# Graph attention on one core: prefix sums stored per tile, tile carries added by a second gather, spread rows fetched through memory

**Profile.** One profiled execution on the slowest core, in us unless ns is written; L12 is line 12 of the kernel. 1 busy time (PEld: TensorE's weight loads), 2 busy tenths in 40 slices (PEclk: granted clock), 3 DMA queues, 4 the chain that ended last, 5 costly groups with the idle time before them and its releaser, 6 DMA issues.

```text
span 2359.0 us, 32149 instructions
## 1 busy us (share of the span) xinstructions
PE 2160.9 (92%) x9456; PEld 1619.9 (69%) x9456; DVE 1400.0 (59%) x2799; ACT 1343.1 (57%) x2172; POOL 606.8 (26%) x799
## 2 busy tenths in 40 slices
PE   4779999898999999999999999999999998999865
PEld 3548677685867768686776858677685867768554
DVE  5327465574756657475665847557584755747455
ACT  1345575646556564656656565665656666465643
POOL 1131403224041331404133140413314041331400
PEclk6889999999999999999999999999999999999987
DMA  4261534525254362525436152543615354261521
GB/s 156 92 204 51 185 122 146 180 95 184 92 177 147 127 198 85 179 98 183 147 124 201 69 181 106 183 152 114 205 69 180 110 174 165 103 214 59 182 72 45
DMA packets 210684, 327.61 MB, mean 139 GB/s; under 512 B 35603, under 2 KB 118291, under 8 KB 210581
## 3 DMA queue, kind: packets, MB, share of 16 engines
q1 hardware_dynamic: 177812, 225.69, 29.3%
q0 software_dynamic: 32768, 100.88, 12.7%
HBM read 175.31 MB, written 151.20 MB: 138 GB/s over the span
## 4 chain that ended last, share of the span: by engine, by line
PE 75%; DMA 12%; issue 4%; DVE 4%; ACT 3%; SPq 1%; POOL 1%; POOLq 0%; ACTq 0%; DVEq 0%
PE ps L713 12%; PE ps L640 10%; PE ps L645 8%; PE ps L662 7%; PE ps L619 5%; PE ps L621 5%; PE ps L620 5%; PE ps L673 4%; DMA got<-sums,split_i 3%; DMA resid<-act_rows 3%; PE ps L703 3%; PE ps L653 2%; DMA sums<-s_out 2%; DMA out_dram<-y 2%; PE ps L582 2%
## 5 line engine op out<-in xcount | busy, mean ns | idle before, releaser
L713 PE MATMUL ps<-h,p 128*128 128x259 f32 x2048 | 463.5, 384 | 6.9 <-ACT p L844 5.0
L713 PEld LDWEIGHTS ps<-h,p 128*128 128x128 f32 x2048 | 389.5, 191 | 84.6 <-issue 23.9
L490 POOL DMA_INDIRECT sorted_rows<-hrow,rank_i x128 | 154.5, 1207 | 939.0 <-DVE rank_i L989 815.7
L1059 DVE SCALAR_TENSOR_TENSOR p<-alpha,key_rest,beta 128x512 f32<-128x512 f32 x256 | 189.0, 749 | 249.5 <-PE ps L713 212.4
L640 PE MATMUL ps<-h_sorted,steps 128*128 128x512 f32 x512 | 253.8, 605 | 13.1 <-POOL steps L508 13.0
L796 ACT ACTIVATE s_out<-ps 128x512 f32<-128x512 f32 x256 | 152.0, 594 | 162.3 <-PE ps L645 153.8
L662 PE MATMUL ps<-post,w_sb 128*128 128x256 f32 x1024 | 234.0, 382 | 1.3 <-DVE post L1019 1.3
L662 PEld LDWEIGHTS ps<-post,w_sb 128*128 128x128 f32 x1024 | 194.9, 191 | 31.4 <-DVE post L1019 4.6
L645 PE MATMUL ps<-s_out,ident 128*128 128x512 f32 x448 | 215.6, 592 | 0.0
L508 POOL TENSOR_SCALAR steps<-tri,e_key 128x128 f32<-128x128 f32 x256 | 110.0, 437 | 400.2 <-PE ps L640 211.5
L619 PE MATMUL ps<-wf_hi,act_hi 128*128 128x512 f32 x512 | 205.9, 402 | 0.0
(11 more groups left out here) (144 smaller groups left out, 3784.0 us busy)
## 6 DMA issues: line engine op xcount, KB each, us to landing
sums<-s_out SPq DMA_DIRECT2D x256, 256.0 KB, 3.1
h_sorted<-sorted_rows SPq DMA_DIRECT2D x64, 513.0 KB, 5.7
act_rows<-act_f SPq DMA_DIRECT2D x128, 256.0 KB, 2.0
resid<-act_rows SPq DMA_DIRECT2D x64, 512.0 KB, 5.7
x_in<-x_dram SPq DMA_DIRECT2D x32, 512.0 KB, 5.2
y<-x_dram SPq DMA_DIRECT2D x32, 512.0 KB, 4.4
out_dram<-y SPq DMA_DIRECT2D x32, 512.0 KB, 5.6
adj_in<-adj_dram SPq DMA_DIRECT2D x8, 512.0 KB, 3.3
```

Of the source, the lines that this page charges most:

```text
L713: last = pe.matmul(ps[:, q, 0:H2 + 1], p[:, n % RING, block_of(q)], h2[:, j, 0:H2 + 1], start=(j == 0), stop=(j == NT - 1))
L1059: dve.scalar_tensor_tensor(p[:, n % RING, :], alpha[:, nodes(h)], key_rest[:, j:j + 1], beta[:, nodes(h)], ALU.add, ALU.max).then_inc(p_to ...
```

**Old kernel.**

| what | value |
|---|---|
| median time | 2351.88 us |
| profiled execution, own time | 2360.72 us |
| its span | 2359.0 us |
| TensorE matmul busy | 2160.9 us, 92% |
| VectorE busy | 1400.0 us, 59% |
| ScalarE busy | 1343.1 us, 57% |
| GpSimd busy | 606.8 us, 26% |
| moved by DMA | 327.61 MB, 139 GB/s in the mean |
| mean granted TensorE clock | 0.948 |

**Task.**

```python
def _gat(inp, adj_mask, W, a):
    h = jnp.matmul(inp, W)
    f1 = jnp.matmul(h, a[:F_, 0]); f2 = jnp.matmul(h, a[F_:, 0])
    e = jax.nn.leaky_relu(f1[:, :, None] + f2[:, None, :], 0.2)
    if adj_mask is not None:
        e = jnp.where(adj_mask[None, :, :] > 0, e, NEG_INF)
    att = jax.nn.softmax(e, axis=2)
    return jax.nn.elu(jnp.einsum('bij,bjf->bif', att, h))

out = jax.nn.relu(x @ mlp1_w + mlp1_b);  residual = out          # x: (16, 1024, 256)
out = jax.nn.elu(_gat(out, None, W_fc, a_fc)) + residual          # 512 features
out = jax.nn.relu(out @ mlp2_w + mlp2_b);  residual = out
out = jax.nn.relu(jax.nn.elu(_gat(out, adj, W_hand, a_hand)) + residual)
return _layernorm(x + out)
```

**Modification.**

`preC` is gone: each of the 16 tile sums is stored as it is, without the tiles before it. The sums of the first kind (m = 0) go to rows k*128 to k*128+127 as before; those of the second kind (m = 1) lose their last row and go to rows k*128+1 to k*128+127, 127 rows, and the first row of each tile is zero, set once. The row that holds a tile's total goes by a small transfer to row k of a buffer `carry`; when all are there, two products with a triangle of 8 (`cmm`) make the carries of the 8 tiles, ScalarE copies them (`cc`), and `cd` stores 8 rows to memory. A second indirect transfer for each node tile (`gacc`) then gathers the carry row by `split_i >> 7` and adds it to what `gath` fetched. The three spread rows are made otherwise: a transpose to a few partitions (`srow`, `abt`), a copy (`src`, `abc`), a store to memory (`srd`, `abd`) and a load with the row repeated for 128 partitions (`srl`, `abl`). Four `gath` and all `gden` move to the end of the turn of their own graph, and all five lists have a new order.

```diff
 "Q":   ... act:4:0 srd:0:1 act:5:0 srl:0:1 abd:0:1 act:6:0 outd:1:2 abl:0:1 act:7:0 hs:0:0 ... S:15:0 cd:0:0
 "PE":  att2:11:2 cmm:0:1 att2:12:2 att2:13:2 att2:14:2 att2:15:2 xt:0:0 mlp1:0:0 mlp1:1:0 tr:0:1 tr:1:1 ...
        h:3:0 turn:0:0 abt:0:1 h:4:0 ... h:7:0 att2:0:1 ... att2:7:1 preT:0:0 preT:1:0 preT:2:0 den:0:0 preT:3:0
        ... preT:10:0 att2:8:1 preT:11:0 ... preT:15:0 att2:9:1 att2:10:1
 "POOL": gacc:0:1 gacc:1:1 gacc:2:1 gacc:3:1 gath:4:1 ... gath:7:1 gacc:4:1 ... gacc:7:1 ... gath:3:0
...
-                        sp.dma_start(sums_dram[k * P + m:(k + 1) * P + m, m * H:(m + 1) * H], s_out[:, n % 4, :])\
+                        sp.dma_start(sums_dram[k * P + m:(k + 1) * P, m * H:(m + 1) * H], s_out[0:P - m, n % 4, :])\
                           .then_inc(s_stored[n % 4], 16)
+                        total = m * (P - 1)
+                        sp.dma_start(carry[k:k + 1, m * H:(m + 1) * H], s_out[total:total + 1, n % 4, :])\
+                          .then_inc(s_stored[n % 4], 16)
+                    elif kind == "cd":
+                        hold(carry_ready, T(1, 1, ahead))
+                        hold(r_ready, T(8, 0, ahead))
+                        sp.dma_start(carry_dram, carry[0:NT, :]).then_inc(carry_stored, 16)
+                    elif kind == "abl":
+                        hold(ab_stored, T(16, 16, ahead))
+                        hold(p_top, T(16, 0, ahead))
+                        sp.dma_start(alpha_beta[:], row_dram[0:2, :].rearrange("(o s) n -> o (s n)", o=1)
+                                     .to_broadcast([P, 2 * N])).then_inc(ab_loaded, 16)
...
+                    elif kind == "gacc":
+                        wait(pool, got_loaded[n % 4], T(32, 16 * (n // 4 + 1), ahead))
+                        if n == 0:
+                            wait(pool, carry_stored, T(16, 16, ahead))
+                        pool.sem_inc(waited_pool)
+                        pool.indirect_dma_start(
+                            got[:, n % 4, :], None, carry_dram,
+                            bass.IndirectOffsetOnAxis(ap=split_tile[:, n:n + 1], axis=0),
+                            compute_op=ALU.add).then_inc(carried[n % 4], 16)
...
+                        pe.matmul(ps[:, 4 + n % 3, :], steps[:, n % 4, :], h_sorted[:, k, 0:H], start=True, stop=True)\
+                          .then_inc(tri_done, 1)
+                    elif kind == "cmm":
+                        for i in range(4):
+                            wait(pe, s_stored[i], T(128, 128, ahead))
+                        wait(pe, sums_read, T(16, 16, ahead))
+                        for m, first in enumerate((1, 2 * P)):
+                            last = pe.matmul(ps[:, 4 + m, :], tri[0:NT, first:first + P],
+                                             carry[0:NT, m * H:(m + 1) * H], start=True, stop=True)
+                        last.then_inc(carry_done, 1)
...
-                        else:
-                            wait(pe, sums_read, T(16, n - 1, ahead))
-                            edge = P - 1 if m else 0
-                            pe.matmul(acc, ident[:, edge:edge + 1].to_broadcast([P, P]), s_out[:, (n - 2) % 4, :],
-                                      start=False, stop=True).then_inc(rest_done, 1)
...
-                        for t in range(NT):
-                            last = pe.matmul(ps[:, 2 + t // TH, block_of(t % TH)],
-                                             key_pos[:, t:t + 1].to_broadcast([P, P]), ident[:], start=True, stop=True)
-                        last.then_inc(seen_row_done, 1)
+                        pe.transpose(ps[0:NT, 2, 0:P], key_pos[:], ident[:]).then_inc(seen_row_done, 1)
...
                     elif kind == "sev":
-                        if n < 2:
-                            wait(act, tri_done, T(16, n + 1, ahead))
-                        else:
-                            wait(act, rest_done, T(14, n - 1, ahead))
-                        wait(act, s_stored[n % 4], T(64, 16 * (n // 4), ahead))
+                        wait(act, tri_done, T(16, n + 1, ahead))
+                        wait(act, s_stored[n % 4], T(128, 32 * (n // 4), ahead))
                         act.activation(s_out[:, n % 4, :], ps[:, 4 + n % 3, :], ACT.Copy).then_inc(sums_read, 1)
```

More of the change, by code:

```diff
@@ L30 @@
+        dend:0:0 S:4:0 y:0:1 S:5:0 S:6:0 S:7:0 S:8:0 resd:0:0 S:9:0 S:10:0 S:11:0 S:12:0 S:13:0 S:14:0 S:15:0 cd:0:0
         """,
     "POOL": """
[L32 to L35, removed]
+        gacc:0:1 gacc:1:1 gacc:2:1 gacc:3:1 gath:4:1 gath:5:1 gath:6:1 gath:7:1 gacc:4:1 gacc:5:1 gacc:6:1 gacc:7:1
@@ L36 @@
+        rstd:1:2 scat:0:0 scat:1:0 scat:2:0 scat:3:0 scat:4:0 scat:5:0 scat:6:0 scat:7:0 T:0:0 T:1:0 T:2:0 cum:0:0
+        T:3:0 T:4:0 T:5:0 T:6:0 T:7:0 T:8:0 T:9:0 T:10:0 T:11:0 T:12:0 T:13:0 gden:0:0 gden:1:0 T:14:0 T:15:0
+        gden:2:0 gden:3:0 gden:4:0 gden:5:0 gden:6:0 gath:0:0 gath:1:0 gden:7:0 gath:2:0 rstd:0:1 gath:3:0
         """,
     "PE": """
-        att2:9:2 preC:8:1 preC:9:1 preT:10:1 preT:11:1 preC:10:1 preT:12:1 preC:11:1 preT:13:1 preT:14:1 preC:12:1
-        preC:13:1 preT:15:1 preC:14:1 preC:15:1 att2:10:2 att2:11:2 att2:12:2 att2:13:2 att2:14:2 att2:15:2 xt:0:0
@@ L40 @@
[L40 to L44, removed]
@@ L45 @@
-        preC:2:0 preC:3:0 preT:4:0 den:0:0 preT:5:0 preC:4:0 preC:5:0 preT:6:0 preT:7:0 preC:6:0 preT:8:0 preC:7:0
-        att2:8:1 preT:9:0
+        att2:11:2 cmm:0:1 att2:12:2 att2:13:2 att2:14:2 att2:15:2 xt:0:0 mlp1:0:0 mlp1:1:0 tr:0:1 tr:1:1 mlp2:0:1
+        mlp2:1:1 tr:2:1 tr:3:1 h2:0:1 h2:1:1 mlp2:2:1 mlp2:3:1 mlp1:2:0 mlp1:3:0 res:0:1 h2:2:1 h2:3:1 tr:4:1 tr:5:1
+        xt:1:0 mlp2:4:1 mlp2:5:1 tr:6:1 tr:7:1 h2:4:1 h2:5:1 mlp2:6:1 mlp2:7:1 mlp1:4:0 h2:6:1 h2:7:1 mlp1:5:0
+        lspr:0:1 srow:0:1 mlp1:6:0 mlp1:7:0 res:1:1 h:0:0 res:2:1 krow:0:0 krow:1:0 h:1:0 frow:0:0 res:3:1 h:2:0
@@ L47 @@
+        h:3:0 turn:0:0 abt:0:1 h:4:0 h:5:0 h:6:0 h:7:0 att2:0:1 att2:1:1 att2:2:1 att2:3:1 att2:4:1 att2:5:1
+        att2:6:1 att2:7:1 preT:0:0 preT:1:0 preT:2:0 den:0:0 preT:3:0 preT:4:0 preT:5:0 preT:6:0 preT:7:0 preT:8:0
+        preT:9:0 preT:10:0 att2:8:1 preT:11:0 preT:12:0 preT:13:0 preT:14:0 preT:15:0 att2:9:1 att2:10:1
         """,
     "ACT": """
-        exp:7:2 part:4:2 part:5:2 part:6:2 part:7:2 low:0:1 low:1:1 xthi:0:0 ee:0:1 eee:0:1 scale:0:2 low:2:1
-        low:3:1 ee:1:1 eee:1:1 low2e:2:2 relu:0:0 e21:2:2 relu2:0:1 relu2:1:1 e22:2:2 low:4:1 relu:1:0 low:5:1
@@ L51 @@
[L51 to L59, removed]
+        low2e:2:2 part:7:2 low2e:3:2 e21:2:2 xthi:0:0 low:0:1 low:1:1 ee:0:1 eee:0:1 low:2:1 low:3:1 ee:1:1 eee:1:1
+        relu:0:0 e22:2:2 e21:3:2 relu:1:0 relu2:0:1 relu2:1:1 h2c:0:1 acthi:0:0 acthi:1:0 relu2:2:1 relu2:3:1
@@ new lines @@
+        low:4:1 low:5:1 ee:2:1 eee:2:1 relu:2:0 low:6:1 relu:3:0 low:7:1 acthi:2:0 ee:3:1 eee:3:1 h2c:1:1 relu2:4:1
+        relu2:5:1 e22:3:2 xthi:1:0 acthi:3:0 h2c:2:1 relu2:6:1 relu2:7:1 h2c:3:1 act2n:0:1 relu:4:0 src:0:1
+        acthi:4:0 relu:5:0 acthi:5:0 relu:6:0 acthi:6:0 act2n:1:1 relu:7:0 acthi:7:0 scale:1:2 hrow:0:0 act2n:2:1
+        krowc:0:0 krowc:1:0 frowc:0:0 hrow:1:0 act2n:3:1 hrow:2:0 abc:0:1 hrow:3:0 sign:0:0 hrow:4:0 sign:1:0
+        hrow:5:0 hrow:6:0 hrow:7:0 exp:0:1 sign:2:0 exp:1:1 sign:3:0 sign:4:0 exp:2:1 sign:5:0 exp:3:1 sign:6:0
@@ L60 @@
+        sign:7:0 ekeys:0:0 part:0:1 sev:0:0 part:1:1 sev:1:0 sev:2:0 low2e:0:1 e21:0:1 sev:3:0 denc:0:0 sev:4:0
+        part:2:1 sev:5:0 sev:6:0 exp:4:1 sev:7:0 part:3:1 sev:8:0 e22:0:1 sev:9:0 low2e:1:1 sev:10:0 sev:11:0
+        e21:1:1 sev:12:0 exp:5:1 sev:13:0 sev:14:0 sev:15:0 e22:1:1 exp:6:1 bexp:0:0 cc:0:0 exp:7:1 scale:0:1
+        part:4:1 part:5:1 part:6:1
         """,
     "DVE": """
-        add:0:2 add:1:2 var:0:2 dsum:0:1 rsum:1:2 comb:0:1 comb:1:1 comb:2:1 shift:0:2 xtlo:0:0 comb:3:1 max:0:1
@@ L63 @@
[L63 to L67, removed]
@@ new lines @@
+        v:3:1 xtlo:1:0 add:3:2 k2a:0:1 k2b:0:1 actlo:3:0 actlo:4:0 var:1:2 actlo:5:0 actlo:6:0 shift:1:2 actlo:7:0
+        seen:0:1 seen:1:1 seen:2:1 seen:3:1 seen:4:1 seen:5:1 seen:6:1 seen:7:1 f2col:0:0 rows2:0:1 rank:0:0
+        rank:1:0 rank:2:0 rank:3:0 f1:0:0 ranki:0:0 rank:4:0 rank:5:0 rank:6:0 rank:7:0 ranki:1:0 topm:0:1 topm:1:1
+        msk:0:1 msk:1:1 topm:2:1 topm:3:1 msk:2:1 msk:3:1 topm:4:1 msk:4:1 topm:5:1 topm:6:1 msk:5:1 topm:7:1
+        msk:6:1 msk:7:1 topm:8:1 top:0:0 topm:9:1 msk:8:1 gap:0:0 topm:10:1 topm:11:1 rsum:0:1 topm:12:1 msk:9:1
@@ L71 @@
+        msk:10:1 msk:11:1 topm:13:1 msk:12:1 ridx:0:0 msk:13:1 add:0:1 add:1:1 topm:14:1 topm:15:1 var:0:1 msk:14:1
+        msk:15:1 shift:0:1 rsum:1:1
         """,
@@ L95, in build @@
     sorted_dram = nc.dram_tensor("sorted_rows", [N, HW], F32, kind="Internal").ap()
-    sums_dram = nc.dram_tensor("sums", [N + 1, 2 * H], F32, kind="Internal").ap()
+    sums_dram = nc.dram_tensor("sums", [N, 2 * H], F32, kind="Internal").ap()
+    carry_dram = nc.dram_tensor("carry", [NT, 2 * H], F32, kind="Internal").ap()
```

(162 more changed lines are left out.)

31 lines of the change are left out of this document (10 added, 21 removed).

**Effect.** The edit cost 58.4% of the run time.

The changed kernel takes 3729.73 us (median of four runs, 3722.56 to 3733.49) against 2352.79 us before: a ratio of 1.584, 95% interval 1.581 to 1.588. The profiled execution has a span of 3720.8 us. First its page: the engines' busy times and the granted clock in 40 slices.

A forecast was written before the change was run, and what follows sets the result against it. TensorE was taken to bound the kernel before; after, 117 us of TensorE work, 91 us waiting and 5 us gaps make 213 us a turn; sixteen plus 138 us give some 3540, lowered to 3450 us, between 2900 and 3800.

The forecast's parts named there:

- The store on one engine: Prefix-sum stores: each 127-row store stays on one DMA engine, 12.7 us, eight in line 102 us; about 112 us to the carries.
- The rest of a turn: Turn outside the store stretch: 117 us of TensorE work, some 21 us of it under the stores, and about 5 us of gaps.
- 117 us of TensorE work: Whole turn: the TensorE work left in each turn after the change, 117 us of a predicted 213 us.
- 5 us of gaps: Whole turn: other gaps, about 5 us, added to TensorE work and 91 us of waiting.
- 8 to 10 us of waits: Chain of store, carry products, store and accumulating gather: its longer waits cost 8 to 10 us a turn, against the savings.
- By this alone the kernel would gain about 6 us in each of 16 turns.: Whole turn, if 127 rows are dealt to all engines: 6 us gained a turn, about 2255 us; faster given 0.16.
- The saving: TensorE: fourteen carry products and three spreads saved, less two carry products and two transposes: 15 us a turn.
- The sum: Whole kernel: sixteen turns of 213 us plus 138 us of start and end, some 3540 us; forecast set a little below.

**Why the prediction was right.**

**The main cause.** Eight of the sixteen prefix-sum stores of a turn lost one row, 127 in place of 128, and such a store runs on one DMA engine of sixteen. With 127 rows a store takes about 10 us; eight come in line, the SP queue stands while it issues behind them, ScalarE's copies wait for the buffers, and TensorE waits for the copies and at last for all stores. Giving the stores 128 rows again, with the rest of the change kept, brought the kernel from 3729.73 to 2626.32 us; taking the one row away in the kernel before took it from 2352.61 to 3372.67 us; 122 rows, 2 x 61, gave 3064.26 us and twice the rate. The DMA share with one such store in flight was 0.07 with 127 rows and 0.13 with 122, one and two sixteenths; with a 128-row store in flight as well it was 1.02. The Trainium skill, "DMA: Bandwidth & Descriptors", section "Why a DMA increments its semaphore by 16 and not by 1", says that a transfer of this kind uses the largest count of engines up to 16 that divides the rows. These traces agree for 127, 122 and 128 rows; a rule by powers of two would give the same three counts, and no run here tells the two apart.

**The store on one engine.** The prediction put such a store at 12.7 us, from the mean rate of an engine in the kernel before, 20.4 GB/s, and had eight of them in line: 112 us from the first store to the carries. The mechanism held and the price was high: alone, an engine moved 25 to 26 GB/s, so a store took 10 us, the copies came every 11 to 12 us, and the stretch to the carry products was 94 us.

**The rest of a turn.** The prediction added 117 us of TensorE work and 5 us of gaps, and took 21 us of that work as done under the stores. That leaves 101 us for the rest of a turn; it was 129 us (223 less 94). TensorE was busy for 106 us of it, where the prediction had 96, and idle for 23, where it had 5. Here two things were priced too low. The granted clock stands at 0.50, the lower level of 1.2 GHz, at the end of the stores, after TensorE had done nothing for some 35 us; it is 0.70 in the mean of the next 29 us, and 0.72 in that of the 74 us in which the tile products wait for the stores. So the same products take longer, a pass of a tile product 861 ns in the mean against 605 before: matmul busy time is 134 us a turn, as much as before, though 12% of the instructions are gone (8336 of 9456 left). And the second gather has no term of its own in this sum beyond the 5 us of gaps; the 8 to 10 us of waits that the prediction set against the savings stand only in its estimate of the change without slow stores.

**"By this alone the kernel would gain about 6 us in each of 16 turns."** This is the step that failed. It said what the change does if the stores are not slow: 15 us of TensorE's work saved a turn, less 8 to 10 us of waits for the longer chain to the second gather, so 2255 us. With 128-row stores the kernel took 2626.32 us, 17 us a turn more than before. The prediction counted the second gather as one longer chain. But there are eight of them a turn, each with 512 KB, and adding on the way they land in 9.9 us where the first gather takes 6.3. Leaving the second gather out gave 2397.26 us, leaving out only the adding 2490.18 us: 229 us in all, 136 of them for the adding. In the 128-row kernel TensorE was busy 110 us less than before (2050.9 against 2160.9) and idle 369 us more (567 against 198); its two waits behind the fetched rows were 269 us, 75 before, and its clock was 0.73 and 0.86 in the two stretches after the carry products, 0.94 in the 53.5 us after the prefix sums before.

The saving did not come out whole either. Without the second gather TensorE was busy 2019.3 us, 142 us less than before where 15 us a turn make 240, and idle 374 us in place of 198; that kernel is still 43 us above the kernel before. Which of several small waits takes this up stays open.

**The sum.** The two errors have opposite signs, 18 us a turn too much for the stores and 28 us too little for the rest; that they largely cancel is luck. The sum was some 3540 us, and the prediction went below it because one engine alone might be quicker than the mean. It was quicker, but the time lay above the sum. So 3450 us came out for 3729.73, inside the range of 2900 to 3800.

**What to carry to other kernels.**

Count the rows of every transfer that a change trims: dropping one row of 128 made a store take 10 us, where the whole ones beside it landed in 2.2 us, and it did so to a kernel that was bound by TensorE. When a wait is for DMA and the DMA share is low, take a window in which only that transfer is on its way and divide the share by one sixteenth: 0.07 and 0.13 name one engine and two. And a short transfer that shares a semaphore or an engine with a long one can take the blame in the list of waits: ScalarE's 898 us of waits for the 2 KB rows fell to 79 us when the stores ahead of them had 128 rows, with the rows still there. Look at what was issued just ahead.

**What the runs showed of the hardware.**

- One DMA engine alone moved 25 to 26 GB/s with rows of 2 KB, and two moved 51, above the 20.4 GB/s an engine that the busy queue of the kernel before gives; the rows of 2 KB issued among such stores landed in 8.5 us in the median, and issuing one took up to 9.5 us of the SP queue, 0.5 us where the stores had 128 rows.
- An indirect gather of 512 KB that adds to what lies in SBUF took 1.57 us of GpSimd's time and landed in 9.9 us; the same gather without adding took 0.96 and 6.7 us. In engine time the two were unlike as well. Without a second gather the software queue took 13.7% of 2393.0 us for 100.88 MB; with it 168.00 MB took 25.9% of 2618.3 us where it adds and 20.5% of 2487.8 us where it does not. That is 84 us of engine time per MB added with the adding (0.259 x 2618.3 x 16 less 0.137 x 2393.0 x 16, over 67.1), and 43 us without.
